# Rolling the steady rounds of a two-layer attention and expert kernel into a hardware loop on each engine

## The chip, the cores and the metric

The kernel runs on one core of one Trainium2 chip. The time is that of the device for one execution, in microseconds, and lower is better. Five engines work side by side, each with its own stream of instructions: TensorE (PE, with its weight loads shown as PEld), VectorE (DVE), ScalarE (ACT), GpSimd (POOL) and SyncE (SP), which issues most transfers. They meet through semaphores alone.

## What is computed

`x` and a context are 16 batches of 256 tokens, 256 wide, in float32. Two layers follow each other:

```python
x = x + L0_xattn(ctx, ctx, layernorm(x))      # one head, 256 wide
x = x + L0_ffn(layernorm(x))                  # 32 heads 8 wide, then an expert FFN, expert = batch % 8
x = x + L1_xattn(layernorm(x), ctx)           # one head, with a score of each token with itself
x = x + L1_ffn(layernorm(x))                  # 16 heads 16 wide, then top-2 routing over 8 experts
```

The last step routes every token to two experts with 1,024 places each, so it needs all tokens first. The program is therefore two stages: `layers`, which does all but the last FFN for each batch, and `experts`, which sorts the tokens and runs the eight experts.

## The kernel before

**Rounds.** `layers` goes through the batches in rounds. In round r the 8-wide heads of batch r run, and the 16-wide heads of batch r-2; beside them `lin2` (thread P) does the middle of batch r-1 (its output projection, expert FFN, second cross attention, and the projections of the 16-wide heads), and `lin1` (thread Q) does the end of batch r-2 and the start of batch r+1 (the first cross attention and the projections of the 8-wide heads). Thread S computes scores on PE into banks 0 and 1 and their maxima on DVE (L628, L960), T turns the maxima and folds them into the queries (L645, L981), E computes the shifted scores on PE and their exponentials on ACT (L665, L1187), and V multiplies by the values (L680) and copies the sums out (L1199).

**Order.** All five engines follow one string, `ORDER`, of 123 letters a round: at each letter the engine issues the next piece of that thread. It starts with `QQPSPPSPQTSPE` and ends with `TEPEQVEQV`. At the head of a round DVE takes the moments of the next x (L927 to L935), POOL turns them into a factor (L480), DVE normalizes (L940), PE turns the context (L572) and the head outputs (L703), and the first scores of the 16-wide heads run. The last letters are the `v` projection of batch r+1 (L579) and the last group of values.

**Streams.** `schedule` calls `round_` from plain Python, so each engine's stream holds every round from -1 to 17 one after the other, with constants in all waits and addresses. Rounds -1, 0 and 1 leave work out at the start, rounds 15, 16 and 17 at the end; rounds 2 to 13 are whole, and differ in the batch number and in which of two buffers is used (`par`).

**Batch numbers.** The pieces compute their waits from the batch: `Events.at(rnd, name)` is `rnd * number of events + place + 2`, and the heads wait for `base + n` with `base = now(eng, b * heads)`. `now` and `wait_first` (L38 to L48) are written for values in registers as well; before, `layers` passes plain integers to them. Tests such as `first(b)` and `isinstance(b, int) and b < 2` drop a wait only where the batch is a plain integer.

**The expert stage** has one hardware loop on each engine already (`Fori`, at L1409, L1447, L1485, L1537 and L1669), of four iterations of four units each. Its waits are against registers, and two of its ACT and DVE operands have addresses from registers.

Of the kernel before, what the change touches and what calls it, by code (L numbers as in the profile page):

```python
# [99 lines left out]
def idle(n):  # L100

    return iter([0] * n)
# [12 lines left out]
ORDER = "QQPSPPSPQTSPETSETPSVEPTSTEQVSETQSETPQSVPSETPSQESPSQVPTSPQSETPSPEPSQVETPEPVESQTPESPSQEVPETSQPQESPVEQTPSQVEPQETPSVEPTEPEQVEQV"  # L115


def schedule(n, threads):

    def round_(r, par, b=True, p=True, a=True, d=True):
        running = threads(r, par, b, p, a, d)
        for name in ORDER:
            next(running[name])

    round_(-1, 1, b=False, p=False, d=False)
    round_(0, 0, p=False, d=False)
    round_(1, 1, d=False)
    for r in range(2, n - 3, 2):
        round_(r, 0)
        round_(r + 1, 1)
    round_(n - 2, 0)
    round_(n - 1, 1, a=False)
    round_(n, 0, b=False, a=False)
    round_(n + 1, 1, b=False, p=False, a=False)  # L140


def layers(nc, a, out, scratch, sem, ident, ones, cst, logits, bank):
    B, S, D = a["x"].shape
    NE, _, FD = a["L0_ffn_w1"].shape
    DC, FC = D // P, FD // P
    assert S == 2 * P and DC == 2 and FC == 8 and B % NE == 0 and B % 2 == 0
# [8 lines left out]
    with ExitStack() as stack:  # L156
# [162 lines left out]
        def _(sp):  # L319
# [98 lines left out]
            def lin2(b, par):  # L418
# [28 lines left out]
                    fetch(16, b, c)  # L447
                yield

            schedule(B, lambda r, par, b, p, a_, d: {  # L450
                "S": idle(N_SCORE), "T": idle(N_TURN), "E": idle(N_EXP), "V": idle(N_VALUE),
                "P": lin2(r - 1, 1 - par) if p else idle(N_LIN2), "Q": lin1(r + 1, r - 2, par, a_, d)})
            sp.wait_ge(s_store, 16 + B * 32)
# [4 lines left out]
        def _(g):  # L458
# [68 lines left out]
            def lin2(b, par):  # L527
# [25 lines left out]
                yield  # L553
                yield from idle(3)

            schedule(B, lambda r, par, b, p, a_, d: {
                "S": idle(N_SCORE), "T": idle(N_TURN), "E": idle(N_EXP), "V": idle(N_VALUE),
                "P": lin2(r - 1, 1 - par) if p else idle(N_LIN2), "Q": lin1(r + 1, r - 2, par, a_, d)})

# [2 lines left out]
        def _(t):  # L562
# [232 lines left out]
            def lin2(b, par):  # L795
# [88 lines left out]
                product(6, zTP, wD["wv"]).then_inc(*E.tick("v"))  # L884
                yield

            schedule(B, threads)


        @block.vector  # L890
        def _(v):
# [262 lines left out]
                x.then_inc(*dve["D1"].tick("v"))  # L1154
                yield

            schedule(B, threads)


        @block.scalar  # L1160
        def _(s_):
# [146 lines left out]
                    yield  # L1308
                yield

            schedule(B, threads)


def experts(nc, a, out, scratch, sem, ident, ones, cst, logits, bank):
# [449 lines left out]
```

## Time and profile before

| what | us |
|---|---|
| median of 3 runs | 2268.64 |
| lowest, highest | 2267.97, 2269.22 |
| profiled execution, its time | 2269.22 |
| its span, first to last instruction | 2267.4 |
| expert stage, PE's loop | 1872 to 2245 |

Of the span, the rounds take up to about 1740 us, the routing up to 1872 us, and the experts the rest. A row of the profile that groups instructions gives, after the bar, their busy time and mean duration, then the idle time of the engine just ahead of them and who ended it. Names with a q (PEldq, ACTq, SPq) are the sequencer's own instructions: waits, register arithmetic, branches and the issuing of transfers; they don't count as busy.

### The profile page before, as it was taken

Reading aid. Unit: us, or ns where it says so; the run is one execution under the profiler, and the core shown is the slowest. Engines: PE = TensorE matmul, PEld = TensorE weight load, DVE = VectorE, ACT = ScalarE, POOL = GpSimd, SP = SyncE. Lnnn points to the kernel's source line nnn. Section 1 sums busy time; section 2 is a strip of 40 time slices with the busy share of each in tenths; the row PEclk is TensorE's granted clock in tenths of the full one; section 3 lists DMA queues with packets and bytes.
Section 4 is the critical chain, followed back from the end, with each engine's and each line's share of the span. In section 5 each row is a group of like instructions: output and inputs, shape, how many; then the busy total and the mean of one; then the engine's idle time right before and its main releaser. Section 6 shows DMA issues by size and latency. Waiting matters only on the chain. (4 is left out here: it accounts for less than half of the span.)

```text
span 2267.4 us, 39127 instructions
## 1 busy us (share of the span) xinstructions
PE 1969.0 (87%) x13779; PEld 1461.5 (64%) x13779; DVE 1354.0 (60%) x3560; ACT 1047.0 (46%) x2004; POOL 499.0 (22%) x413
## 2 busy tenths in 40 slices
PE   5689999999999999999999999999865009999996
PEld 4456666676666767667676666766543008998986
DVE  2346667666676766666666676656433406767664
ACT  1244556565555655556566555645421003423332
POOL 1102121221312212121220312112020461222232
PEclk8689999999999999999999999999975559999998
DMA  5222351424424142352424434142122443444343
GB/s 169 75 75 87 105 185 52 159 76 132 148 96 159 58 146 98 110 173 71 159 68 140 131 109 158 40 154 66 63 84 74 142 136 100 86 114 88 77 88 70
DMA packets 223336, 244.84 MB, mean 108 GB/s; under 512 B 12651, under 2 KB 214316, under 8 KB 223169
## 3 DMA queue, kind: packets, MB, share of 16 engines
q1 hardware_dynamic: 210832, 226.57, 31.2%
q0 software_dynamic: 12336, 16.10, 4.1%
q8 instruction: 97, 1.59, 0.3%
q14 instruction: 71, 0.57, 0.1%
HBM read 158.24 MB, written 85.33 MB: 107 GB/s over the span
## 5 line engine op out<-in xcount | busy, mean ns | idle before, releaser
L960 DVE TENSOR_REDUCE MX<-bank 128x2 f32<-128x512 f32 x768 | 492.9, 683 | 226.5 <-PE bank L628 225.3
L1187 ACT ACTIVATE PT<-bank 128x512 f32<-128x512 f32 x768 | 416.6, 596 | 213.1 <-PE bank L665 211.7
L628 PE MATMUL bank<-KS,QS 32*128 32x256 f32 (+1 forms) x1536 | 199.3, 338 | 39.5 <-DVE MX L960 27.4
L680 PE MATMUL bank<-PT,VA 128*32 128x256 f32 x3072 | 215.7, 400 | 11.4 <-ACT PT L1187 10.1
L665 PE MATMUL bank<-QM,KS 32*128 32x256 f32 (+1 forms) x1536 | 194.8, 332 | 10.9 <-ACT PT L1187 10.4
L628 PEld LDWEIGHTS bank<-KS,QS 32*128 32x128 f32 (+1 forms) x1536 | 118.6, 191 | 127.5 <-issue 70.2
L1545 ACT ACTIVATE hid<-bank,b1T 128x512 f32<-128x512 f32 x128 | 87.9, 687 | 234.9 <-issue 152.9
L665 PEld LDWEIGHTS bank<-QM,KS 32*128 32x128 f32 (+1 forms) x1536 | 120.2, 192 | 109.7 <-issue 84.3
L1456 POOL DMA_INDIRECT out_dram<-yo,rows x64 | 106.1, 1658 | 292.6 <-DMA out_dram<-yo,rows 138.8
L1512 PE MATMUL bank<-W2h,hTh 128*128 128x256 f32 x512 | 145.6, 284 | 0.0
L1512 PE MATMUL bank<-W2h,hTl 128*128 128x256 f32 x512 | 144.4, 282 | 0.0
L1512 PE MATMUL bank<-W2l,hTh 128*128 128x256 f32 x512 | 144.2, 282 | 0.0
L1199 ACT ACTIVATE OS<-bank 128x256 f32<-128x256 f32 x192 | 73.8, 384 | 150.1 <-PE bank L680 149.0
L680 PEld LDWEIGHTS bank<-PT,VA 128*32 128x32 f32 x3072 | 83.0, 112 | 92.8 <-issue 35.7
L480 POOL TENSOR_TENSOR rrB<-uwB,cst 128x4 f32<-128x4 f32 x16 | 16.3, 1018 | 570.0 <-DVE uwB L935 570.0
L981 DVE TENSOR_TENSOR QM<-QS,bank 128x256 fp32r<-128x256 f32 x256 | 106.2, 415 | 36.0 <-PE bank L645 35.4
L579 PE MATMUL bank<-qTP,W 128*128 128x256 f32 x512 | 127.2, 392 | 0.0
L831 PE MATMUL bank<-W,HT 128*128 128x256 f32 x512 | 125.4, 388 | 0.0
L645 PE MATMUL bank<-cst,MT 128*128 128x128 f32 x512 | 110.9, 300 | 6.1 <-issue 3.2
L1480 PE MATMUL bank<-cst,xg 128*128 128x128 f32 x136 | 18.6, 282 | 110.6 <-DMA xg<-slots_dram 110.6
L579 PEld LDWEIGHTS bank<-qTP,W 128*128 128x128 f32 x512 | 94.1, 194 | 19.2 <-issue 6.2
L831 PEld LDWEIGHTS bank<-W,HT 128*128 128x128 f32 x512 | 92.4, 190 | 20.2 <-issue 6.2
(277 smaller groups left out, 3850.2 us busy)
## 6 DMA issues: line engine op xcount, KB each, us to landing
W<-in_L_ffn_w_dram SPq DMA_DIRECT2D x54, 1024.0 KB, 7.4
KS<-k_dram SPq DMA_DIRECT2D x64, 512.0 KB, 5.3
QS<-q_dram SPq DMA_DIRECT2D x64, 512.0 KB, 5.8
xg<-slots_dram SPq DMA_DIRECT2D x18, 520.0 KB, 3.9
slots_dram<-zeros SPq DMA_DIRECT2D x16, 520.0 KB, 4.0
k_dram<-qTQ SPq DMA_DIRECT2D x32, 256.0 KB, 2.5
q_dram<-pTQ SPq DMA_DIRECT2D x32, 256.0 KB, 7.0
k_dram<-PRP SPq DMA_DIRECT2D x32, 256.0 KB, 2.5
```

Source lines behind the costliest of these rows:

```text
L579: i = mm(halves(b)[:, o, :], lhsT[:, c, o * P:(o + 1) * P], rhs[:, c, :], start=c == 0, stop=last and c == 1)
L628: x = mm(halves(u)[:, r, :], Q[strip, slot, r * P:(r + 1) * P], K[strip, slot, :], start=True, stop=True)
L645: x = t.transpose(bank[4][:, D + r * P:D + (r + 1) * P], MT[h.width][:, slot % 2, r, :], ident)
L665: x = mm(halves(2 + u)[:, kc, :], K[strip, slot, kc * P:(kc + 1) * P], QM[strip, slot % 2, :], start=True, stop=True)
L680: x = mm(bank[4][SLOT * j:SLOT * (j + 1), 0:D], V[:, kc, n * per:n * per + SLOT], PT[:, n % 8, kc, :], start=kc == 0, stop=kc == 1, tile_p ...
L831: x = mm(halves(7)[:, r, :], HT[:, f, r * P:(r + 1) * P], W2[:, f, :], start=f == 0, stop=f == FC - 1)
L960: v.tensor_reduce(MX[:, slot % 2, j, :], halves(u), AX, ALU.max, negate=True).then_inc(h.maxed, 1)
L981: v.tensor_tensor(QM[:, slot % 2, :], QS[h.width][:, slot, :].bitcast(F32), bank[4][:, D:2 * D], ALU.add).then_inc(h.shifted, 1)
L1187: s_.activation(PT[:, n % 8, :, :], halves(2 + n % 2), ACT.Exp, scale=h.scale).then_inc(h.exp, 1)
L1456: g.indirect_dma_start(out=out, out_offset=bass.IndirectOffsetOnAxis(ap=rows_[j % 2][:, r:r + 1], axis=0), in_=yo[j % 2][:, r, :], in_offs ...
L1512: x = mm(bank[YB[r]][:, 0:D], hT[p][:, f, r * P:(r + 1) * P], W2S[i][q][:, f, :], start=(n, f) == (0, 0), stop=(n, f) == (len(TERMS) - 1, ...
L1545: s_.activation(hid[:, f % 4, :], bank[HB[f % 4]][:, :], ACT.Relu, bias=b1T[:, bass.ds(e, 1), f]).then_inc(s_hid, 1)
```

## The change

`schedule` gets the engine's `Fori` and uses it for the whole rounds. Rounds 2 to 13 are written once as a pair (`par` 0, then 1) and run six times; rounds -1, 0, 1 and 14 to 17 stay as they were. Inside the loop `r` is a value in a register: every `b`, every awaited count that comes from it and every address with it (the slices `x_d[b]`, `ctx_d[b]`, `w1_d[e]`, `tok_d[e]`, `res_d[e]`, `slots_d[e]`, the bias column of b1T and the place in `logits`) is worked out by the engine's sequencer as it runs.

```diff
-def schedule(n, threads):
+def schedule(fori, n, threads):
     def round_(r, par, b=True, p=True, a=True, d=True):
         running = threads(r, par, b, p, a, d)
         for name in ORDER:
             next(running[name])
...
-    for r in range(2, n - 3, 2):
+    with fori(2, n - 3, 2) as r:
         round_(r, 0)
         round_(r + 1, 1)
...
-            schedule(B, lambda r, par, b, p, a_, d: {
+            schedule(sp.Fori, B, lambda r, par, b, p, a_, d: {
...
-            schedule(B, lambda r, par, b, p, a_, d: {
+            schedule(g.Fori, B, lambda r, par, b, p, a_, d: {
...
-            schedule(B, threads)
+            schedule(t.Fori, B, threads)
...
-            schedule(B, threads)
+            schedule(v.Fori, B, threads)
...
-            schedule(B, threads)
+            schedule(s_.Fori, B, threads)
```

## Rows read from the trace of the kernel before

**Rows 1.** The first lines of the profile page: span, busy time of each engine

```profile
span 2267.4 us, 39127 instructions
...
PE 1969.0 (87%) x13779; PEld 1461.5 (64%) x13779; DVE 1354.0 (60%) x3560; ACT 1047.0 (46%) x2004; POOL 499.0 (22%) x413
```

**Rows 2.** Busy time by stretch: two rounds each, then the experts' loop

```profile
core 0: us, PE busy (x) PEld busy (x) DVE busy (x) ACT busy (x) POOL busy (x), PEclk, DMA share, GB/s
...
1010.00:1205.00 195.00, 188.77 (x1412) 133.67 (x1410) 131.88 (x360) 113.77 (x226) 41.17 (x35) 1.00 0.37 119
1872.00:2245.00 373.00, 372.27 (x2392) 337.39 (x2393) 252.69 (x540) 132.31 (x192) 99.98 (x60) 0.99 0.41 92
```

**Rows 3.** PE's sequencer at L712, lin1's first wait: all rounds

```profile
L712 PEldq EVENT_SEMAPHORE  x15: 51/51/51, 66.1 to 1400.3; - x15
```

**Rows 4.** The same line from 800 to 1020 us

```profile
L712 PEldq EVENT_SEMAPHORE  x3: 51/51/51, 815.6 to 1010.7; - x3
```

**Rows 5.** PE's waits in eight rounds, 425 to 1205 us: total, times, longest

```profile
PE bank L628 <- DVE MX L960: 6.2, 16, 0.4
PE bank L572 <- DVE AOP L1000: 3.2, 8, 0.4
PE bank L703 <- DVE AOP L1000: 3.2, 8, 0.4
PE bank L665 <- ACT PT L1187: 3.1, 8, 0.4
...
PE bank L628 <- DMA QS<-q_dram: 0.4, 1, 0.4
```

**Rows 6.** PE in order of time at the head of round 10

```profile
1010.64 1.07 PE L680 MATMUL bank<-PT,VA 128*32 128x256 f32 x16
1011.64 0.66 PE L572 MATMUL bank<-cst,CXA 128*128 128x128 f32 x4
...
1012.66 0.50 PE L628 MATMUL bank<-KS,QS 64*128 64x256 f32 x4
...
1014.61 0.50 PE L628 MATMUL bank<-KS,QS 64*128 64x256 f32 x4 [0.42 <-DVE MX L960]
```

**Rows 7.** PE's sequencer at L1485, the experts' loop on PE

```profile
L1485 PEldq ALU_OP  x4: 32/32/32, 1966.7 to 2247.7; - x4
L1485 PEldq COMPARE_BRANCH  x4: 76/210/229, 1966.9 to 2247.8; - x4
```

**Rows 8.** PE in order of time where that loop branches back

```profile
1968.73 0.28 PE L1512 MATMUL bank<-W2h,hTl 128*128 128x256 f32 x1
1968.85 0.62 PE L1500 MATMUL bank<-xgTh,W1h 128*128 128x512 f32 x2
```

**Rows 9.** DVE in order of time where its expert loop branches back

```profile
1969.93 0.45 DVE L1698 TENSOR_SCALAR yo<-yo,gate 128x256 f32<-128x256 f32 x1
1970.58 0.16 DVE L1675 SCALAR_TENSOR_TENSOR where<-xg,cst 128x4 f32<-128x4 f32 x1 [0.20 <-issue]
```

**Rows 10.** Transfer queues of the page: packets, MB, share of 16 engines

```profile
q8 instruction: 97, 1.59, 0.3%
q14 instruction: 71, 0.57, 0.1%
```

**Rows 11.** Transfers: times issued, KB each, median us to landing

```profile
QS<-q_dram SPq DMA_DIRECT2D x64, 512.0 KB, 5.8
...
tk<-tokens_dram SPq DMA_DIRECT2D x32, 128.0 KB, 2.4
```

**Rows 12.** DVE in order of time at the head of round 10

```profile
1007.97 0.69 DVE L950 TENSOR_TENSOR cTQ<-bank,pTQ 128x512 fp32r<-128x512 f32 x1 [2.16 <-ACT pTQ L1254]
1008.58 0.74 DVE L927 BATCH_NORM_STATS2 bnA<-X 128x6 f32<-128x256 f32 x2
...
1011.15 0.73 DVE L940 TENSOR_SCALAR NQ<-X,mvA,rrA 128x256 f32<-128x256 f32 x2 [1.21 <-POOL rrA L480]
1012.77 0.26 DVE L998 RECIPROCAL rh<-bank 128x16 f32<-128x16 f32 x1 [0.89 <-PE bank L703]
```

**Rows 13.** ACT in order of time at the head of round 10

```profile
1012.34 0.60 ACT L1168 ACTIVATE cxTQ<-bank 128x512 f32<-128x512 f32 x1
1016.63 0.60 ACT L1168 ACTIVATE nTQ<-bank 128x512 f32<-128x512 f32 x1 [3.70 <-PE bank L572]
```

**Rows 14.** ACT's table loads between 815 and 1010 us

```profile
L1277 ACT ACT_TABLE_LOAD x6 | 7.7, 1283 | 0.1
```

**Rows 15.** POOL in order of time at the head of round 10

```profile
1010.09 1.03 POOL L480 TENSOR_TENSOR rrA<-uwA,cst 128x4 f32<-128x4 f32 x1 [13.09 <-DVE uwA L935]
```

**Rows 16.** SP in order of time at the head of round 10

```profile
1006.89 0.37 SPq L365 DMA_DIRECT2D QS<-q_dram  x1
```

**Rows 17.** Register arithmetic of PE's expert loop at L1497

```profile
L1497 PEldq ALU_OP  x112: 32/32/32, 1872.8 to 2232.0; - x112
L1497 PEldq FUSED_REGOPS  x16: 37/37/42, 1872.6 to 2224.6; - x16
```

**Rows 18.** SP in the experts' loop: a transfer whose address is in a register

```profile
1971.71 0.37 SPq L1419 DMA_DIRECT2D xg<-slots_dram  x1
```

## The prediction

> **What bounds the kernel now.** I read the page first, then the busy time by stretch. PE is busy 1969.0 of 2267.4 us [rows 1]; in a pair of steady rounds it is busy 188.8 of 195 us at the full clock, with DVE at 131.9 and ACT at 113.8, and in the experts' loop 372.3 of 373 us [rows 2]. So PE bounds both stages, and a stall of another engine counts only if it reaches PE. The change touches rounds 2 to 13. L712 is issued once a round, 15 times, the last at 1400.3, at the head of round 14 [rows 3]; heads of rounds 8 and 10 lie at 815.6 and 1010.7, so a pair lasts 195.1 us [rows 4] and the six pairs run from about 230 to 1400 us. Then PE's waits: over eight rounds, the five listed kinds make 16.1 us, 41 waits of 0.4 us [rows 5], and the idle time of a pair is 6.2 us [rows 2]. The order of time shows where: at the head of a round, where few threads are open and PE, DVE and ACT hand over to each other [rows 6]. In the rest of a round PE has no gap.
>
> **What goes and what comes.** Nothing of the arithmetic goes: the same matmuls, reductions and transfers run in the same order on the same buffers. What comes is a taken branch on each engine between pairs (five, after rounds 3, 5, 7, 9 and 11), code that must be in place behind it, register arithmetic for the awaited counts and addresses, and perhaps a table load on ACT. The waits which a plain integer used to drop (batch 0 and 1) ask for counts long reached, and cost one sequencer instruction each.
>
> **The branch itself.** The experts' loop shows it. PE's sequencer branches at 1966.9 in at most 229 ns [rows 7], while PE starts the first matmul of the next iteration at 1968.85, with no gap to the one before [rows 8]: the sequencer was 1.9 us ahead. On DVE 0.20 us are lost [rows 9]. Price with the code in place: nothing on PE where the sequencer leads by more than 0.3 us.
>
> **The code behind it.** Two queues bring instructions during the run: q8 97 packets, q14 71 [rows 10]. PE executes 27,558 matmuls and loads [rows 1], of which the experts' loop is 4,785 in four passes [rows 2]; counted once per place in the code that is 27,558 - 3/4 x 4,785 = 23,970. If q8 is PE's, a packet holds 23,970 / 97 = 247 of them, and the experts' loop, 1,196, takes 4.8 packets. It shows no stall from the second pass on [rows 8], so 4.8 packets stay in place. The new loop holds 2,822 [rows 2], or 11.4 packets before register arithmetic. No row shows a loop of that size. The bounds are: all of it stays (no fetch), or the head is gone at each of five branches and must be fetched while PE waits. I take the second: code is fetched throughout the run, and 11.4 is 2.4 times what the rows show to stay.
>
> Here the Trainium skill speaks against the change. "Runtime: NRT & Kernel Launch", section "Instruction fetch mechanics", says that each engine streams its instructions through a small memory, that PE's holds 2048, and that a taken branch to a target outside the two current pages stalls for a fetch. The experts' loop is longer than two pages of 256 and shows no stall, so on that count the trace disagrees; by its 2048 the new loop doesn't fit, which gives the fetch that I assume.
>
> What one fetch costs: a q8 packet takes 0.3% x 16 x 2267 / 97 = 1.1 us (0.9 to 1.3 for a share rounded to 0.1%) [rows 10]. That is the transfer alone and the low end. A small load from DRAM lands 2.4 us after its issue, one in the crowded part of a round 5.8 us [rows 11]; the last is the high end. The nearest row is the small load; its packets are small, so I add half of the packet's 1.1: F = 3.0 us.
>
> What lies over it: at a round's head PE's sequencer is at L712 at 1010.7 [rows 4], and the branch would stand just ahead of it. PE still has the 16 matmuls of V from 1010.64 to 1011.64, when the first of the new round starts [rows 6]. So the cover is about 0.9 us, against 0.3 for branch and restart plus F. PE stalls F - 0.6: 2.4 us at F = 3.0, 0.5 at 1.1, 5.2 at 5.8. Five times: 12.0 us (2.5 to 26). A full PE has no slack to win it back, since the idle time that follows (0.4 us each) waits for DVE's work on PE's own, later, outputs.
>
> **The other engines at the same branch.** DVE's last piece starts at 1007.97 and the next at 1008.58 [rows 12]; its branch can be taken at about 1008.1, so with 0.35 + 3.0 us the moments start at 1011.4, 2.8 us late, and NQ ends at 1011.88 + 2.8 = 1014.7. DVE must then be free for rh, which needs PE's L703: 1012.77 now, 1015.2 with PE 2.4 us late. Covered, with 0.5 us to spare; PE decides, and if DVE's code stayed nothing would change. ACT idles 3.70 us between cxTQ and nTQ [rows 13] and comes back at about 1015.5; PE needs cxTQ for nTQ at about 1016 + 2.4. Covered, and so is a table load of 1.28 us [rows 14] if one is needed at the head. POOL idles 13.09 us ahead of its first piece; SP passes the branch only after its fetches for the 8-wide heads, and its next urgent transfer is at the end of a round [rows 15, 16]. Both zero.
>
> **Register arithmetic.** PE's expert loop does one such instruction per wait at most, 32 to 42 ns each [rows 17], and about 0.1 us apart from the next one (ALU_OP at 2247.7, branch at 2247.8, [rows 7]). I count some 210 waits a round on PE and take 150 such instructions, as some share a value: 15 us of 97.5 in the sequencer, which has slack wherever PE does 128-row projections. Where PE runs gapless it is hidden. It can show at the 7 hand-overs a round where PE idles now, 41 listed in 8 rounds and the rest smaller [rows 5], by 0 to 0.1 us each: 0 to 0.7 us a round. I take the middle, 0.35, since most values are computed before the wait and not after it: 12 x 0.35 = 4.2 us (0 to 8.4). SP: a transfer with its address in a register still takes 0.37 us to issue [rows 18]. QS for the 16-wide heads is issued at 1006.89 [rows 16], its landing at the median of 5.8 us [rows 11] would be 1012.7, and the scores start at 1012.66 [rows 6]: no margin by these rows, and one wait of 0.4 in 8 rounds [rows 5]. A few tenths later there are inside the 0 to 8.4.
>
> **Sum.** 12.0 + 4.2 = 16.2 us on the profiled execution's 2269.22 (span 2267.4 and 1.8 around it) gives 2285.4; that execution was 0.6 above the median, so 2284.8. I say 2285.
>
> **Rivals.**
> 1. *The code stays, or its fetch hides.* If PE's memory holds 12 packets, or the fetch starts before the branch is taken, only register arithmetic is left: 2268.6 + 0 to 4.2 = 2269 to 2273. For it: the experts' loop pauses nowhere. Against: that loop is less than half as long. It decides when F falls below 0.6 us. This is the side of "not slower". Chance 0.19.
> 2. *The fetch is slow.* A q8 packet queues behind the fetches of KS and QS, which are under way just then; F = 5.8, 26 + 4.2 us, 2299. DVE comes back at 1014.3, NQ ends at 1017.5, against PE's 1012.77 + 5.2: PE still decides. For it: the 5.8 us of QS. Against: a single packet on a queue of its own. Chance 0.15.
> 3. *Arithmetic drains PE's lead.* V issues 32 instructions in about 1.0 us, so the sequencer gains little lead there, and T has three waits for two transposes of 0.3 us. If each of the 28 T and V pieces lost 0.05 us, 1.4 us a round, 17 on top of the 12 of the fetch: 2298. For it: short pieces, three waits each. Against: gapless PE with projections between the pieces. Chance 0.12.
> 4. *It gets faster.* Only by chance, through transfers falling elsewhere. No row gives a mechanism. 0.04.
>
> The forecast holds the other 0.50, with its own range 2277 to 2293.
>
> **How the numbers follow.** No change and 0.2% (4.5 us), about what a measurement can tell, part at 2273.2. Rival 1 lies under it but for 0.02, and fetches near the low end (2.5 + 0 to 4.2) give 2271 to 2275, another 0.03 under it. So same 0.20, slower 0.76, faster 0.04. The range runs from 2270 (it leaves out half of rival 1 and rival 4) to 2302 (both slow rivals, but not both together).
>
> **What the profile after would show.** If the loop is fetched again each pass, q8 has about as many packets as now plus some for arithmetic, 12 rounds x 150 / 247 = 7, so 100 to 112; if it stays, ten rounds of 5.7 packets are missing, about 40. PE should have a gap of about 2.4 us, ended by "issue", ahead of L572 at the heads of rounds 4, 6, 8, 10 and 12 and none at 5, 7, 9, 11. Pairs should last 195.1 + 2.4 + 0.7 = 198 us. Gaps of 0.4 us should be up to 0.1 longer. The experts' stage must be unchanged. I am wrong if the heads of odd rounds lose as much as those of even ones, or if PE's matmuls get new gaps in mid-round.

## The result and the profile after

| | before | after |
|---|---|---|
| median, us | 2268.3 (4 runs, 2267.93 to 2269.22) | 2305.5 (4 runs, 2303.97 to 2306.47) |
| ratio, 95% interval | | 1.0163 (1.0145 to 1.018) |
| profiled execution, us | 2269.22 | 2296.69 |

The loop costs 37.2 us. The forecast was 2285.0 with a range of 2270 to 2302: the sign is right, but the forecast loss of some 16 us is less than half of what was measured, and the time lies outside the range. The profiled execution is 9 us below the median of the timed ones: it reached the head of round 2 at 227.28 us, where before has 231.34, and gained nearly 6 us more in the last rounds and the routing, stretches that hold no part of the change. So its steps are to be read, not its total. Single executions of one kernel lay up to 20 us apart in the experiments and went with the mean granted clock, so there the interval of the ratio decides; where a difference is given in us, it is that of the medians.

The page after, its first line and the two instruction queues. The answer to [rows 10] is 110 and 100 packets, where before had 97 and 71:

```profile
span 2294.9 us, 42817 instructions
...
q8 instruction: 110, 1.80, 0.3%
q14 instruction: 100, 0.82, 0.1%
```

PE's waits in eight rounds, 425 to 1205 us after, the stretch of [rows 5] (total, times, longest). The first line is new, and large. The hand-overs keep their 0.4 us each; what else is new are small waits for DVE (on `diag` and `NP`), 1.6 us in eight rounds:

```profile
PE bank L572 <- issue: 24.6, 4, 6.8
PE bank L628 <- DVE MX L960: 4.0, 11, 0.4
PE bank L572 <- DVE AOP L1000: 3.3, 8, 0.4
```

The sequencers at L134, the loop: operation, times, shortest, median and longest in ns, first and last start. The one branch of 83 ns on PE is that of the last pass, which falls through; the median is 7.1 us:

```profile
L134 PEldq COMPARE_BRANCH  x6: 83/7106/7547, 421.1 to 1433.7; - x6
L134 DVEq COMPARE_BRANCH  x6: 60/68/68, 418.4 to 1431.0; - x6
L134 ACTq COMPARE_BRANCH  x6: 40/45/45, 422.2 to 1434.7; - x6
```

The five taken ones on PE lasted 7.47, 7.46, 5.52, 6.75 and 7.55 us, 34.7 in all. On DVE and ACT the branch itself is short and the gap stands behind it: their next sequencer instruction came 2.9 to 3.3 us (DVE) and 5.3 to 6.6 us (ACT) later. On POOL it came after 0.2, on SP after 0.3, which leaves no room for a fetch.

All engines in order of time at the head of round 4, the first taken branch (the stretch that [rows 6, 12, 13] show at the head of round 10):

```profile
418.88 0.37 SPq L365 DMA_DIRECT2D QS<-q_dram  x1
...
419.90 0.50 SPq L365 DMA_DIRECT2D QS<-q_dram  x1
...
421.03 1.07 PE L680 MATMUL bank<-PT,VA 128*32 128x256 f32 x16
...
421.75 0.75 DVE L927 BATCH_NORM_STATS2 bnA<-X 128x6 f32<-128x256 f32 x2 [2.70 <-issue]
...
424.33 0.73 DVE L940 TENSOR_SCALAR NQ<-X,mvA,rrA 128x256 f32<-128x256 f32 x2 [1.21 <-POOL rrA L480]
...
428.92 1.11 PE L572 MATMUL bank<-cst,CXA 128*128 128x128 f32 x4 [6.83 <-issue]
...
430.07 0.60 ACT L1168 ACTIVATE cxTQ<-bank 128x512 f32<-128x512 f32 x1 [7.53 <-PE bank L572]
...
430.93 0.26 DVE L998 RECIPROCAL rh<-bank 128x16 f32<-128x16 f32 x1 [5.86 <-PE bank L703]
```

PE is the last to come back; DVE had finished NQ by 425 and waits 5.86 us for PE. The four transposes of L572 take 1.11 us here and 0.66 in [rows 6]. Busy time by stretch shows why: granted clock (PEclk) 0.64 and 0.67, and at 1.00 again five us later. The share of the transfer engines (the number after it) is 0.93 while PE waits:

```profile
core 0: us, PE busy (x) PEld busy (x) DVE busy (x) ACT busy (x) POOL busy (x), PEclk, DMA share, GB/s
425.00:430.00 5.00, 1.08 (x5) 1.08 (x6) 0.07 (x1) 0.00 (x0) 2.48 (x2) 0.64 0.93 313
430.00:435.00 5.00, 4.96 (x31) 3.94 (x29) 3.76 (x12) 0.60 (x1) 0.00 (x0) 0.67 0.73 228
435.00:440.00 5.00, 3.75 (x29) 2.43 (x27) 4.79 (x14) 2.73 (x6) 0.00 (x0) 1.00 0.43 145
```

The transfers from 421 to 430 us, with the kind, packets, MB and share of each queue; and of each issue the KB and the time to landing. The code has to come through engines that the data keep full, and the data issued ahead of the branch's end take 6.8 to 8.4 us too. The QS of 3.8 us is issued at 429.7, when the branch is over:

```profile
q1 hardware_dynamic: 2805, 2.74, 92.7%
q8 instruction: 2, 0.03, 1.8%
...
KS<-k_dram SPq DMA_DIRECT2D x1, 512.0 KB, 8.4
QS<-q_dram SPq DMA_DIRECT2D x1, 512.0 KB, 3.8
q_dram<-pTQ SPq DMA_DIRECT2D x1, 256.0 KB, 6.8
q_dram<-cTQ SPq DMA_DIRECT2D x2, 128.0 KB, 7.9
```

In the records, the branch begins at 421.15, q8's packet starts only at 426.29, takes 1.03 us, and the branch ends at 428.62. At the other four heads the packet starts 2.4 to 5.2 us after the branch begins and takes 1.0 to 1.7 us, and the branch ends 1.3 to 1.5 us behind its end: what differs most is the wait ahead of the packet.

**The balance.** The time from the first L572 of one round to that of the next was 97.2 us before. After, it is 104.1, 104.1, 102.2, 103.4 and 104.2 us in the five rounds that end with a taken branch, and 98.6 in four of the five that begin after one: 1.1 of that is the slow clock, 0.3 is lost in every pair. From matmul to matmul of the same place, the two profiled executions move apart by 8.07, 8.05, 6.1, 7.35 and 8.14 us at the five heads, together 37.7. PE's gaps are 24.6 us at four heads (the waits above) and 6.93 at the fifth, 31.5; the slow clock behind them 5 x 1.1 = 5.5; the sum is 37.0 us. With the 0.3 of six pairs it is 38.8, against the 37.2 timed, for which the interval allows 33 to 41. Elsewhere in the loop one thing more moves them: in each of the two executions PE's clock fell once with no gap of PE above 0.4 us ahead of it, to 0.50 from 509 to 511 us after and from 796 to 799 us before, which costs 1.5 to 2 us in each and nearly cancels. At the five heads it fell while PE stalled.

At odd heads nothing is lost, as PE in order of time at the head of round 5 shows:

```profile
528.30 0.83 PE L680 MATMUL bank<-PT,VA 128*32 128x256 f32 x12
529.07 0.66 PE L572 MATMUL bank<-cst,CXA 128*128 128x128 f32 x4
```

The experts' loop kept its 371 us of busy PE in 373.

### The profile page after: what moved, and what is told of

It reads as the page before. It is cut to its first block and busy times, and to the rows that moved or that the text cites. A ratio compares the mean times of both kernels' runs of the same rounds, so it can differ in the third digit from the quotient of the medians.

```text
span 2294.9 us, 42817 instructions
## 1 busy us (share of the span) xinstructions
PE 1966.2 (86%) x13779; PEld 1461.5 (64%) x13779; DVE 1352.7 (59%) x3560; ACT 1049.8 (46%) x2004; POOL 500.0 (22%) x413
```

## The experiments

Theory A: each taken branch on PE is a wait for code, the packet for which stands behind data in the transfer engines; nothing else counts. Rivals: register arithmetic, the other engines' branches, a cost that every looped round pays. Medians are to be held against the kernel before on the same chip: 2266.33 for the first four experiments, 2268.0 for the next four, 2264.63 for the last four.

**1. Only PE loops.** All variants by engine use this `schedule`, with `None` for an engine that is to stay written out:

```diff
+    if fori is None:
+        for r in range(2, n - 3, 2):
+            round_(r, 0)
+            round_(r + 1, 1)
+    else:
+        with fori(2, n - 3, 2) as r:
...
-            schedule(B, threads)            # PE
+            schedule(t.Fori, B, threads)
```

> Only TensorE's rounds 2 to 13 are in the hardware loop; the other four engines keep their unrolled streams. Theory A (TensorE waits for its own code at each of the five taken branches): the whole loss stays, about 2305 us against 2268, with five branches of 5 to 8 us in TensorE's sequencer. Theory B (the loss is the register arithmetic and the slower hand-overs of all engines): most of it goes, under 2280 us.

Measured: 2304.18 (4 runs), ratio 1.0163 (1.0139 to 1.0187); q8 110 packets, q14 70. PE's loop alone costs 37.9 us, all of it. q8 is PE's queue, q14 carries the code of the others. PE's five taken branches last 7.0 to 7.5 us.

**2. The reverse: PE written out, the other four loop.** `schedule(None, B, threads)` for PE, `Fori` for the rest.

> The mirror of the first: TensorE keeps its unrolled stream, the other four engines loop. Theory A: no loss, 2268 to 2271 us, since VectorE's fetch of about 3 us lies over its idle time at the head of a round. Theory B: most of the loss stays, 2290 us or more.

Measured: 2296.26, ratio 1.014 (1.0112 to 1.0167). A is refuted in its "nothing else counts": the others alone cost 29.9 us. DVE's next instruction came 3.9 to 5.5 us after its branch, ACT's 4.9 to 5.8 (here and below from the beginning of the branch). PE now waits for DVE (425 to 1205 us):

```profile
PE bank L708 <- DVE AOP L1005: 17.3, 12, 3.5
```

Both losses overlap: with PE later than the others, theirs don't show. That is why 38 and 30 give 37 together and not 68.

**3. Registers without taken branches.** Rounds 2 to 11 as five loops of one pass each, 12 and 13 written out:

```diff
+    for r0 in range(2, n - 5, 2):
+        with fori(r0, r0 + 2, 2) as r:
+            round_(r, 0)
+            round_(r + 1, 1)
+    round_(n - 4, 0)
+    round_(n - 3, 1)
```

> Rounds 2 to 11 as five loops of one pass each, on all engines: every batch number is in a register, no branch is ever taken; rounds 12 and 13 are unrolled with constants. Theory A: 2268 to 2271 us, as the register arithmetic lies beside TensorE's work. Theory B: 5/6 of the loss stays, about 2299 us. My prediction's term for the arithmetic, 0 to 0.7 us a round over ten rounds, would give 2268 to 2275.

Measured: 2266.96 (10 runs), ratio 1.0003 (0.9989 to 1.0018). Registers cost nothing that can be measured. By the trace a pair is some 0.3 us longer, with DVE looped alone 0.4 and with PE looped alone not at all, so these 0.3 are DVE's.

**4. A hint ahead of the branch, on PE only.** The loop gets one more instruction at the beginning of each pass, a branch prefetch hint:

```diff
+def hinted(nc, eng):
+    def fori(start, end, step):
+        return nc.Fori(start, end, step, engines=[eng.engine], hint_back_edge=True)
+    return fori
...
+            schedule(hinted(nc, t), B, threads)
```

> The changed kernel with one more instruction at the head of TensorE's loop, a branch prefetch hint that names the branch at the loop's end. Theory A: if the hint brings the head's code before the branch is taken, TensorE's branch falls from 7 us to under 1 and the time to 2268 to 2275 us; if it does nothing here, 2305. Theory B: no change, 2305.

Measured: 2283.4 (6 runs, 2277.42 to 2297.32), ratio 1.0085 (1.0049 to 1.012). Theory A had 2268 to 2275, so a hint for PE alone gives back less than forecast. The taken branches on PE fell from 7 to 0.35 us, with the same registers and, but for the hint, the same instructions:

```profile
L141 PEldq COMPARE_BRANCH  x6: 88/349/393, 424.5 to 1418.6; - x6
```

So all but 0.35 of the 7 us are the wait for code. What remains, 17 us, goes with DVE and ACT, which come back after 2.8 to 3.2 and 6.0 to 6.5 us; experiment 5 confirms it.

**5. The hint on all engines.**

> The changed kernel with a branch prefetch hint at the loop's head on all five engines. With the hint on TensorE alone its branches fell from 7 us to 0.35 and the time to 2283 us; VectorE still came back 2.8 to 3.2 us after its branch and ScalarE 6.0 to 6.5. Theory A (each engine's own fetch, the latest of them decides): all branches short, 2266 to 2270 us, the unrolled kernel's time. Rival C (what is left after the hint on TensorE is something else, such as longer hand-overs at the head of a round): no gain over 2283.

Measured: 2276.75 (12 runs), ratio 1.004 (1.0026 to 1.0054), 8.7 us above before, where theory A had none. At the five taken branches DVE and ACT come back after 0.4 to 0.6 us and PE loses nothing. The rest stands at a place that I had not looked at, the exit. DVE and then PE in order of time behind the loop, after the last branch, which isn't taken:

```profile
1399.37 0.74 DVE L934 BATCH_NORM_STATS2 bnA<-X 128x6 f32<-128x256 f32 x2
...
1400.49 0.17 DVE L941 TENSOR_SCALAR uwA<-mvA 128x2 f32<-128x2 f32 x1
1405.91 0.17 DVE L942 TENSOR_SCALAR uwA<-mvA 128x2 f32<-128x2 f32 x1 [5.25 <-issue]
...
1408.22 0.29 DVE L1007 TENSOR_TENSOR AOP<-bank,rh 128x128 f32<-128x128 f32 x1
```

```profile
1403.88 0.66 PE L710 MATMUL bank<-cst,OS 128*128 128x128 f32 x4
1408.66 1.09 PE L710 MATMUL bank<-cst,OS 128*128 128x128 f32 x4 [4.12 <-DVE AOP L1007]
```

DVE runs on into round 14, and a few instructions on it stands for 5.25 us, waiting for nothing that the profile shows. The piece from the head to the next group of L572 that reads a context (31.2 us in rounds 2 to 13 of that run, within 0.6) takes 38.7: 7.5 of the 8.7 us. With the hint on PE alone the same place takes 31.1. In the transfer records a packet of q14 starts at 1403.94 and DVE goes on 1.6 us after it has ended, which fits a wait for code. With hints on all engines, then, the waits at the five heads go and one at the exit comes; that DVE's own hint pushed out the code which follows is likely, not shown.

**6. Only DVE loops.**

> Only VectorE loops. Theory A: its fetch of 4 to 5.5 us, less the 1.9 us or so of idle time that lie there, reaches TensorE through the second scores of the head: 2266 + 5 x 2.5 to 3.5 = 2279 to 2284 us. If VectorE's fetch is wholly covered, as I predicted: 2266 to 2268.

Measured: 2300.21, ratio 1.0149 (1.0125 to 1.0172): 32.2 us, far over what either theory had. DVE, then PE, at the head of round 10 (line numbers are 5 above those of before):

```profile
1031.97 0.75 DVE L932 BATCH_NORM_STATS2 bnA<-X 128x6 f32<-128x256 f32 x2 [4.95 <-issue]
...
1034.56 0.73 DVE L945 TENSOR_SCALAR NQ<-X,mvA,rrA 128x256 f32<-128x256 f32 x2 [1.21 <-POOL rrA L485]
1035.21 0.25 DVE L1003 RECIPROCAL rh<-bank 128x16 f32<-128x16 f32 x1
1035.50 0.29 DVE L1005 TENSOR_TENSOR AOP<-bank,rh 128x128 f32<-128x128 f32 x1
```

```profile
1035.93 0.63 PE L708 MATMUL bank<-cst,OS 128*128 128x128 f32 x4 [3.82 <-DVE AOP L1005]
1037.04 0.79 PE L633 MATMUL bank<-KS,QS 64*128 64x256 f32 x4 [0.47 <-DVE MX L965]
1038.73 1.11 PE L708 MATMUL bank<-cst,OS 128*128 128x128 f32 x4 [0.90 <-DVE AOP L1005]
```

And the granted clock behind it, by stretch:

```profile
1035.00:1040.00 5.00, 2.69 (x14) 2.19 (x15) 4.83 (x13) 0.00 (x0) 2.49 (x2) 0.70 0.84 275
1040.00:1045.00 5.00, 5.00 (x26) 3.38 (x24) 3.63 (x11) 2.28 (x4) 0.00 (x0) 0.50 0.49 154
```

PE loses 3.82 us to the wait itself; this head cost 7.1 us in all. The other 3.3 come after it. As I read the rows, PE is at half clock in the stretch of a round where it hands over to DVE at every step, so each of its pieces lengthens the chain; no run separates this.

**7. Only ACT loops.**

> Only ScalarE loops. Theory A: it comes back about 6 us after its branch, against 3.7 us of idle time between its first two pieces in the unrolled kernel: 2266 + 5 x 2 to 3 = 2276 to 2281 us, and with the slower clock after the stall some more. If only TensorE and VectorE matter: 2266 to 2268.

Measured: 2283.05, ratio 1.0066 (1.0043 to 1.0088), 15 us. ACT comes back after 5.0 to 5.5 us, more than the 3.70 that it idles in [rows 13]. PE's wait, 425 to 1205 us:

```profile
PE bank L577 <- ACT cxTQ L1173: 6.9, 4, 1.9
```

**8. The changed kernel with a quarter of the fetched data.** In rounds 2 to 13 the fetches of KS and QS for the 16-wide heads bring one of four groups, 128 KB for 512; the scores of the others are made from old data.

```diff
-            return tile_[:, 4 * c:4 * c + 4, :].bitcast(F32), rows_d[c]
+            n = 1 if width == 16 and steady(b) else 4
+            return tile_[:, 4 * c:4 * c + n, :].bitcast(F32), rows_d[c][:, 0:n, :]
```

> The changed kernel, but in rounds 2 to 13 each fetch of stacked keys and queries for the 16-wide heads brings one of its four groups (128 KB and not 512), so that 1.5 MB less stand in the transfer engines just ahead of the branch; the scores of these heads are then made from old data, the work on all engines is the same. Theory A1 (the fetch of code waits behind this data): TensorE's branches fall from 7 us to 3 or 4, and the loss from 37 to about 15 us. Theory A2 (7 us is the fetch's own latency): branches stay at 7 us and the time at 2304.

Measured: 2288.75, ratio 1.0092 (1.007 to 1.0113), 20.8 us; the code is the same, q8 has 110 packets, and PE's branch fell from 7.1 to 4.25 us at the median (theory A1 had 3 to 4, and a loss of some 15 us):

```profile
L134 PEldq COMPARE_BRANCH  x6: 83/4252/4540, 430.7 to 1427.8; - x6
```

The packet now starts 1.6 to 2.1 us after the branch begins, where it was 2.4 to 5.2: some 3 of the 7 us were the price of the data ahead of it. The share of the transfer engines alone doesn't tell: from 430 to 436 us they were still 85% busy with data here, but these data took 2.7 to 5.1 us and not 7 to 8.

**9. The same quarter fetches with all rounds written out,** the base for experiment 8.

> The kernel before with the same quarter fetches as the earlier experiment with the loop (in rounds 2 to 13 the fetches of KS and QS for the 16-wide heads bring one of four groups, 128 of 512 KB; the scores use old data). It is the base to which that one is to be compared. Theory: the fetches wait for nobody that PE needs, so 2265 to 2270, and the loss of the loop with quarter fetches stays 21 us. Rival: the smaller fetches themselves free time, then this is under 2262 and the loop's own loss there is above 25.

Measured: 2265.68 (10 runs), ratio 1.0012 (0.9995 to 1.0029). The smaller fetches free no time of their own, so the shorter branch is what took 37 us to 21.

**10. The changed kernel, but rounds 8 to 13 written out** (two taken branches).

```diff
-    with fori(2, n - 3, 2) as r:
+    with fori(2, n // 2 - 1, 2) as r:
         round_(r, 0)
         round_(r + 1, 1)
+    for r in range(n // 2, n - 3, 2):
+        round_(r, 0)
+        round_(r + 1, 1)
```

> The changed kernel, but only rounds 2 to 7 are in the loop (three passes) and rounds 8 to 13 are written out: two taken branches instead of five. Theory A (each taken branch is one stall of PE of about 7.5 us with its slow clock behind it, and nothing else costs): before + 2 x 7.5 = 15 us, so about 2282, two branches of 7 to 7.6 us on PE and none behind round 7. Rival (a cost that every looped round pays, register values or the different code): half of the whole loss, 19 us, so 2286, and rounds within a pass longer. These are close in time, so the steps between like matmuls tell: A has steps at two heads only.

Measured: 2282.61 (4 runs), ratio 1.0076 (1.0052 to 1.0101): 18 us, 12 to 23 by the interval, which holds both expectations. The trace tells them apart. The two taken branches on PE last 6.9 and 6.4 us, there are two gaps of PE and none later (300 to 1405 us), and rounds 8 to 13 take 97.2 to 97.6 us each, but for one of 98.1:

```profile
PE bank L575 <- issue: 12.0, 2, 6.2
```

**11. The experts' loop on PE, its body written twice** in the kernel before: two passes of some 2,390 matmuls and loads.

```diff
-            with t.Fori(0, NE // 2) as k:
-                for j in range(4):
+            with t.Fori(0, NE // 2, 2) as k2:
+                for k in (k2, k2 + 1):
+                    for j in range(4):
```

> The kernel before, with the body of PE's loop in the expert stage written out twice (two passes of two, some 2,390 matmuls and loads a pass, one taken branch instead of three). It asks whether a body of about 2,400 finds its head in place. Theory (it does not fit, as the loop of 2,822 does not): the one taken branch lasts microseconds, less than the 7 of the rounds because the queues are quieter there, 2 to 5 us, PE idles for that less the 1.9 us of its lead, so the whole is 2268 to 2272 and q8 has some 10 packets more for the second pass of code that is written twice, minus none. Rival (it fits): the branch stays at 0.2 us, no loss, and q8 stays within 5 packets of 97.

Measured: 2268.92 (10 runs), ratio 1.0032 (1.0018 to 1.0046), 4.3 us slower (7 by the ratio), q8 114 packets for 97, seven more than the ten expected. The one taken branch lasts 3.86 us where it was at most 0.23 [rows 7], and PE in order of time shows the gap that [rows 8] doesn't have:

```profile
L1485 PEldq COMPARE_BRANCH  x2: 83/1971/3859, 2054.6 to 2246.1; - x2
```

```profile
2056.51 0.28 PE L1513 MATMUL bank<-W2h,hTl 128*128 128x256 f32 x1
2059.12 0.72 PE L1501 MATMUL bank<-xgTh,W1h 128*128 128x512 f32 x2 [2.33 <-issue]
...
2060.45 1.05 PE L1501 MATMUL bank<-xgTh,W1l 128*128 128x512 f32 x2
```

So 1,196 matmuls and loads stay in place and some 2,390 don't. The Trainium skill, "Runtime: NRT & Kernel Launch", section "Instruction fetch mechanics", gives PE's instruction memory 2048; both results agree. The wait is 2.33 us, and most of the rest is again the half clock (0.62 becomes 1.05): by 2066 us the two traces have moved apart by 4.2 us.

**12. Only POOL and SP loop.**

> PE, DVE and ACT written out in full, only POOL and SP loop. Theory: their bodies are short and stay in place (their branches took 0.2 to 0.3 us so far), so no loss: 2266 to 2270. Rival: SP's register values make the transfers later, and part of the loss of the runs with DVE alone and with ACT alone came from there: 5 us or more above before, and the waits of PE on KS or QS longer.

Measured: 2266.34 (10 runs), ratio 1.0009 (0.9996 to 1.0023); PE's waits are those of before, line by line. Their branches took 0.2 and 0.3 us. Two of five engines lose nothing: their bodies stay in place. Sequencer instructions counted, a pass is 102 instructions on POOL and 204 on SP, and DVE's pass in the experts' loop, 235, restarts without delay too [rows 9]; a pass of the rounds is 655 on DVE and 513 on ACT, which both wait for code, and 3,073 on PE. No run shows where between 235 and 513 the limit of these engines lies.

## Why the prediction was wrong, step by step

- **Which engine bounds, and that the head of PE's loop isn't in place:** right. The gap stands ahead of L572 at even heads and ends by "issue", odd heads lose nothing, the experts' stage is unchanged. That q8's 110 packets lie in the forecast 100 to 112 is luck in part: I had 7 more for arithmetic, but experiment 3 has 3 more for ten rounds, and the others come with the taken branches, some two packets for each (experiments 3 and 10: 100 and 103).
- **"F = 3.0 us":** this is the step that failed. The taken branches on PE last 5.5 to 7.5 us, 6.95 on the mean, of which the branch itself is some 0.2 [rows 7]. I priced one packet by a small load at its median, 2.4, and by half of its own 1.1, and kept rival 2 at 0.15 because q8 is "a queue of its own". A queue of its own didn't help: the sixteen transfer engines behind all queues were 93% busy while PE waited at the first head. Experiment 8 shows it, and 11 gives the price where there are few data (the transfer engines 24% busy with them from 2054 to 2059 us): 3.86, so even the quiet fetch costs more than I took. The row to use was there. My upper end of 5.8 is the median over all 64 fetches of QS [rows 11]; what counts is what transfers cost in the stretch where the branch falls. The same view of the kernel before, transfers issued from 1008 to 1012.5 us (share of each queue, then KB and us to landing), has 6.5 to 7.8 us at a share of 94%, about what the code then took:

```profile
q1 hardware_dynamic: 1235, 1.23, 94.3%
...
QS<-q_dram SPq DMA_DIRECT2D x1, 512.0 KB, 7.8
q_dram<-pTQ SPq DMA_DIRECT2D x2, 256.0 KB, 7.2
KS<-k_dram SPq DMA_DIRECT2D x1, 512.0 KB, 6.6
q_dram<-cTQ SPq DMA_DIRECT2D x2, 128.0 KB, 6.5
```

- **"PE stalls F - 0.6":** right as a rule, to 0.2 us. 6.95 - 0.6 = 6.3 against gaps of 6.3 (31.5 / 5), and 6.1 with the branch itself taken off F. The term of 12.0 us in the sum measured 31.5.
- **A term that the sum lacks:** PE's granted clock is at its lower level (half, 1.2 GHz) after each of the five stalls of 4.9 to 6.9 us, and 1.1 us are lost each time, 5.5 in all. [Rows 2] show the clock at 1.00 in the steady rounds, where PE never pauses for microseconds, so the price was to be looked for at the start or in the routing.
- **"Register arithmetic 4.2 us":** not there. Experiment 3 measures 0.6 us with an interval from -2.5 to 4.1; the traces give 0.3 a pair, 1.8 in all, and not on PE, which has its lead, but on DVE. PE's stream got 160 such instructions a pair, 80 a round, about half of the 150 that I took.
- **DVE, "covered, with 0.5 us to spare":** true in the changed kernel, for PE is later still. It comes back after 2.9 to 3.3 us, as reckoned (3.35), but by luck. Alone it costs 32 us (experiment 6): there it took 4.7 to 5.8 us. The traces show what differs. In the changed kernel SP issues the fetches of QS, KS and QS from 0.2 to 0.6 us behind DVE's branch on (the first at 418.88, the branch at 418.45), and the q14 packet starts 1.0 to 1.4 us after the branch; in experiments 2 and 6 the first of these fetches is issued 0.4 to 1.3 us ahead of the branch, and the packet starts 1.9 to 3.7 us after it. In the kernel before, too, it is issued ahead of DVE's last piece of the round [rows 12, 16]. The fetches come some 1.5 us later at nearly every head of the runs with PE's batch numbers in registers, experiment 3 included; they wait for the stores `q_dram<-cxTP`, of which the second takes 3.6 to 4.0 us to land in the changed kernel and mostly 2.2 to 2.8 in the one before. Why it does is open.
- **ACT, "covered":** true in the changed kernel for the same reason, that PE is later. It comes back after 5.3 to 6.6 us against 3.70 of idle time; alone 15 us (experiment 7).
- **POOL and SP "both zero":** right (experiment 12).

Rival 2 (the fetch queues behind KS and QS, 2299) named the mechanism and was nearest; its F of 5.8 was too low, and it lacked the clock. It carried 0.15 of the chance. Rival 3 (arithmetic drains the lead) is refuted by experiment 3. Rival 1 (the code stays, or its fetch hides) is refuted by the branches of 7 us. "Control Flow Timing" in the Trainium skill's "Advanced Engine Details and Errata" gives a compare-and-branch some 108 ns; the rows here have 34 to 90 ns on the other engines and on PE where it falls through, some 0.2 us where PE's is taken with the code in place, and up to 7.5 us where it has to be fetched.

## What to carry to other kernels

Before rolling a long body into a loop, compare its instructions on each engine, the sequencer's included, with what a loop of the same trace shows to stay in place, and price each taken branch beyond that as one more transfer of the stretch in which it falls, at what transfers take there: 4 us where the queues were quiet, 7 us where they were full, plus the clock that PE loses by pausing. It should pay to put such a branch where the queues are empty and the engine has lead, not at a head where transfers are issued; of that only experiment 11 is a test, and it still lost 4.3 us for one branch. An engine that seems covered may be so only by the one that is worst, so a cure for that one alone (experiment 4) returns less than its price.

## What the runs showed that I had not expected

- A hint ahead of the branch takes a taken branch on PE from 7 us to 0.35. With hints on all engines DVE had a gap of 5.25 us a few instructions behind the exit.
- The wait shows differently: on PE as a branch of 7 us, on DVE and ACT as one of 45 to 68 ns with an empty stretch of 3 to 6.6 us behind it.
- PE's granted clock was halved behind a pause of 2.33 us too (experiment 11), and at a place of tight hand-overs the half clock cost more than elsewhere: up to 3.3 of 7.1 us at the head shown in experiment 6, against 1.1 in the changed kernel.
- No version with a loop in these rounds beat the kernel before. Of those with taken branches on all engines, the nearest is the one with hints, at 1.004.
